# A four-layer graph network kernel: first stage written out, its two products swapped, sums copied once, first edge rows loaded earlier

**Profile.** How to read it: one execution, slowest core, us unless ns; L and a number is a source line. 1 busy time by engine, 2 the same in 40 slices (tenths; PEclk the granted TensorE clock), 3 DMA queues, 4 the chain that set the end, 5 groups by cost and what they waited for, 6 DMA issues and landing times.

```text
span 2924.0 us, 51935 instructions
## 1 busy us (share of the span) xinstructions
PE 2405.2 (82%) x18584; PEld 1913.3 (65%) x18584; DVE 1973.8 (68%) x3870; ACT 1021.2 (35%) x1659; POOL 1318.1 (45%) x1379
## 2 busy tenths in 40 slices
PE   7786777777779999999999955778777877778787
PEld 6675666666668888888777745555555555555554
DVE  8897999999983433343444446677777777777775
ACT  0004666666660000000111124444544445444444
POOL 1382000000006774771000037777777777777750
PEclk9999999999999999999999977899999999999999
DMA  3016555655559998997666634666666666666654
GB/s 84 8 23 156 224 218 222 233 220 218 226 207 348 343 340 291 330 325 277 238 238 238 239 124 133 184 203 199 201 199 208 203 200 200 198 206 202 203 178 124
DMA packets 231496, 614.98 MB, mean 210 GB/s; under 512 B 62908, under 2 KB 160022, under 8 KB 202304
## 3 DMA queue, kind: packets, MB, share of 16 engines
q1 hardware_dynamic: 158832, 403.92, 40.3%
q0 software_dynamic: 58416, 148.17, 16.7%
q10 hardware_dynamic: 14112, 61.02, 5.9%
HBM read 518.02 MB, written 95.80 MB: 210 GB/s over the span
## 4 chain that ended last, share of the span: by engine, by line
PE 48%; ACT 20%; DVE 13%; issue 8%; DMA 3%; POOL 3%; ACTq 3%; DVEq 1%; POOLq 0%; SPq 0%
PE acc L1715 12%; PE pair L1762 7%; ACT r_l L838 6%; PE acc L1728 5%; DVE sc L1271 4%; PE acc L1661 4%; ACT r_zq L782 4%; PE pair L1779 4%; ACT r_l L840 3%; PE psA L1599 3%; POOL r_rows L706 2%; DVE r_rows L1269 2%; ACTq L765 2%; PE pair L1681 1%; PE pair L1798 1%
## 5 line engine op out<-in xcount | busy, mean ns | idle before, releaser
L706 POOL DMA_INDIRECT r_rows<-kv_tab,idx_cur x882 | 835.1, 947 | 274.0 <-issue 272.5
L1715 PE MATMUL acc<-r_zq,r_rows 128*128 128x256 f16 x3920 | 433.3, 273 | 6.3 <-DMA r_rows<-adj 4.4
L1715 PEld LDWEIGHTS acc<-r_zq,r_rows 128*128 128x128 bf16 x3920 | 384.5, 98 | 52.2 <-issue 4.6
L696 POOL DMA_INDIRECT r_oh<-z_tab,src_all x324 | 316.1, 975 | 135.0 <-issue 101.6
L1762 PE MATMUL pair<-r_zq,r_l 128*128 128x128 f32 x1764 | 239.5, 291 | 157.1 <-DVE r_rows L1269 88.2
L1779 PE MATMUL pair<-r_oh,r_w 128*128 128x512 bf16 (+1 forms) x1716 | 363.6, 367 | 0.0
L782 ACT CAST r_zq<-pair 128x784 bf16<-128x784 f32 x392 | 305.6, 836 | 163.9 <-PE pair L1681 163.4
L1762 PEld LDWEIGHTS pair<-r_zq,r_l 128*128 128x128 f32 x1764 | 216.9, 198 | 190.3 <-DVE r_rows L1269 108.0
L688 POOL DMA_DIRECT2D z_tab<-r_zq x49 | 26.4, 539 | 614.6 <-DVE r_zq L1079 614.6
L1836 PE MATMUL acc<-r_rows,r_oh 128*128 128x136 f32 x1764 | 228.7, 291 | 87.1 <-DVE r_rows L1283 87.1
L1728 PE MATMUL acc<-r_zq,r_rows 128*128 128x256 f16 x2401 | 293.6, 273 | 1.9 <-DVE r_zq L1079 1.9
(11 more groups left out here) (229 smaller groups left out, 3628.7 us busy)
## 6 DMA issues: line engine op xcount, KB each, us to landing
r_rows<-adj SPq DMA_DIRECT2D x129, 1568.0 KB
adj<-r_zq SPq DMA_DIRECT2D x49, 1568.0 KB, 5.4
r_oh<-adj SPq DMA_DIRECT2D x132, 512.0 KB, 4.3
r_rows<-in_edge_attr ACTq DMA_DIRECT2D x49, 1152.0 KB, 5.7
r_tab<-drow_tab SPq DMA_DIRECT2D x49, 576.0 KB, 4.4
r_rows<-kv_tab,idx_cur POOLq DMA_INDIRECT x882, 3.2
r_rows<-adj SPq DMA_DIRECT2D x12, 640.0 KB, 4.4
kv_tab<-store POOLq DMA_DIRECT2D x49, 128.0 KB, 6.1
```

The lines of the kernel that those rows point to most:

```text
L696: pool.indirect_dma_start(zrows[:, n % 2, k, :], None, z_tab[t], bass.IndirectOffsetOnAxis(ap=src_all[:, w, k:k + 1], axis=0)).then_inc(s_ ...
L706: pool.indirect_dma_start(rows[:, w.mod(2), k * D2:(k + 1) * D2], None, kv_tab, bass.IndirectOffsetOnAxis(ap=idx_cur[:, w.mod(2), k:k + 1] ...
L1715: m = mm(acc[:, G % 2, 0:D2], aslot[:, d % 3, s, :], z[:, s, :], start=(s == 0), stop=(s == NW - 1))
```

**Starting point.**

| what | value |
|---|---|
| median of 3 runs | 2927.53 us (2925.74 to 2928.43) |
| the profiled execution | 2925.7 us, span 2924.0 us, granted TensorE clock 0.979 |
| busy over the span | PE 2405.2 us (82%), DVE 1973.8 (68%), ACT 1021.2 (35%), POOL 1318.1 (45%) |
| 150 to 600 us, in the first stage from about 225 on | of 450 us: PE 345.0, DVE 397.4, ACT 245.9, POOL 90.4 |
| 1060 to 1700 us, propagation | of 640 us: PE 627.2, DVE 265.8, ACT 38.8, POOL 209.5 |
| 1800 to 2924 us, mostly attention | of 1124 us: PE 882.9, DVE 811.1, ACT 511.2, POOL 774.8 |

**Task.**

```python
x = _layernorm(x + _L0_gnn_ref(x, edge_index, edge_attr_128, ...))   # first stage
x = _layernorm(x + _L1_gnn_ref(x, W, src, dst))                      # three propagation steps
x = _layernorm(x + _L2_gnn_ref(x, Wq, bq, Wk, bk, Wv, bv, edge_index))  # attention
x = _layernorm(x + _L3_gnn_ref(x, edge_index, edge_attr_128, ...))

def _L0_gnn_ref(x, edge_index, edge_attr, W1, b1, gamma, beta, prelu_a, W2, b2):
    summed = segment_sum(edge_attr, col);  cnt = segment_sum(1, col)
    agg = summed / maximum(cnt, 1)
    h = concatenate([x, agg]) @ W1 + b1
    h = (h - mean(h)) * rsqrt(var(h) + 1e-05) * gamma + beta
    h = where(h >= 0, h, prelu_a * h)
    return h @ W2 + b2
```

**Patch.** The 44 passes of the loop are written out on every engine that runs them, and pass 48 with them (`range(4, NW)`). On TensorE the x product and the product of the sums go from behind block 3 to ahead of block 8, behind the output product; the wait for ScalarE's copies is ahead of both. ScalarE copies the sums of a window once, into the table `ST` that is kept for the last layer, and TensorE reads them there; the same copy goes in attention (`l2_end`). The two roots go from ahead of the fifth copy (`q == 4`) to ahead of the fourth (`q == 3`). The load of window 0's edge rows is issued before the copies of the first half of the tables. The counts of the semaphore `s_tc` follow.

```diff
--- before.py
+++ after.py
@@ -157,10 +157,8 @@
     body(W(0, 3, 0), W(0, 2, 0), W(0, 1, 0))
     if tables_ready is not None:
         tables_ready()
-    with eng.Fori(0, (NW - 5) // 2) as i:
-        for h in range(2):
-            body(W(i, h + 4, 2), W(i, h + 3, 2), W(i, h + 2, 2))
-    body(W(0, NW - 1, 0), W(0, NW - 2, 0), W(0, NW - 3, 0))
+    for v in range(4, NW):
+        body(W(0, v, 0), W(0, v - 1, 0), W(0, v - 2, 0))
     body(None, W(0, NW - 1, 0), W(0, NW - 2, 0))
     body(None, None, W(0, NW - 1, 0))
 
@@ -488,9 +486,9 @@
                  (X[0:LAST, NW - 1, :], A["x"][(NW - 1) * P:N, :])]
         N_CONST = 12
 
-        TP1, TC1, MM1, VAR1, H1 = 3 * NW, 3 * NW, NW, 2 * NW, NW
-        TP2, TC2, MM2, VAR2, H2 = 5 * NW, 5 * NW, 3 * NW, 3 * NW, 3 * NW
-        TP3, TC3, MM3, VAR3, H3 = 6 * NW, 7 * NW, 4 * NW, 4 * NW, 4 * NW
+        TP1, TC1, MM1, VAR1, H1 = 3 * NW, 2 * NW, NW, 2 * NW, NW
+        TP2, TC2, MM2, VAR2, H2 = 5 * NW, 4 * NW, 3 * NW, 3 * NW, 3 * NW
+        TP3, TC3, MM3, VAR3, H3 = 6 * NW, 5 * NW, 4 * NW, 4 * NW, 4 * NW
 
         def at_window(t, w):
             return t[:, bass.ds(w.v, 1), :].rearrange("p a d -> p (a d)")
@@ -618,6 +616,7 @@
                         sp.dma_start(of_round(dst_ap, r),
                                      A[name][bass.ds(first, CHUNK)].rearrange("(p k) -> p k", p=P)).then_inc(g_win, 16)
                 sp.wait_ge(g_tab, 1)
+                sp.wait_ge(s_ea[0], 16)
                 rounds(sp, load_round)
 
                 def load_features(r):
@@ -750,22 +749,24 @@
             copy(tot[:, :], psB[0:NW, 0:WB]).then_inc(s_totc, 1)
             act.wait_ge(s_clip, 1)
             nc.scalar.activation(clip[:, :, :], clip[:, :, :], ACT.Sqrt).then_inc(s_sqrt, 1)
-            def copy_tables(half):
-                for n, (table, a, b) in enumerate(TABLE_COPIES):
-                    act.wait_ge(s_ct, half * 4 + n + 1)
-                    at = (half * HALF + a) * CB
-                    copy((comb_t, lo_t)[table][:, at:at + (b - a) * CB], (psA if n % 2 == 0 else acc[:, 0, :])[:, 0:(b - a) * CB]).then_inc(s_ctc, 1)
-            copy_tables(0)
-            act.wait_ge(s_fold, 1)
-            copy(l3_m[:, :], psA[:, 0:D]).then_inc(s_foldc, 1)
-            copy(l3_v[:, :], psA[:, D:2 * D]).then_inc(s_foldc, 1)
-
             def load_edges(w):
                 act.wait_ge(s_edge, w.v + 1)
                 first = act.value_load(first_i[0:1, bass.ds(w.v, 1)], min_val=0, max_val=E - CHUNK)
                 act.dma_start(ea[:, w.mod(2), :, :].rearrange("p k d -> p (k d)"),
                               A["edge_attr_128"][bass.ds(first, CHUNK), :].rearrange("(p k) d -> p (k d)", p=P)
                               ).then_inc(s_ea[w.mod(2)], 16)
+
+            def copy_tables(half):
+                for n, (table, a, b) in enumerate(TABLE_COPIES):
+                    act.wait_ge(s_ct, half * 4 + n + 1)
+                    at = (half * HALF + a) * CB
+                    copy((comb_t, lo_t)[table][:, at:at + (b - a) * CB], (psA if n % 2 == 0 else acc[:, 0, :])[:, 0:(b - a) * CB]).then_inc(s_ctc, 1)
+            act.wait_ge(s_first, 3)
+            load_edges(W(0, 0, 0))
+            copy_tables(0)
+            act.wait_ge(s_fold, 1)
+            copy(l3_m[:, :], psA[:, 0:D]).then_inc(s_foldc, 1)
+            copy(l3_v[:, :], psA[:, D:2 * D]).then_inc(s_foldc, 1)
 
             def hidden_std(n):
                 act.wait_ge(s_var, n)
@@ -795,11 +796,9 @@
                     copy(xT[:, :], psB[:, D2 + D:2 * D2]).then_inc(s_tc, 1)
                     if summed:
                         act.wait_ge(s_edge, e.v + 1 + CREDIT)
-                        copy(sT[:, :], acc[:, e.mod(2), 0:P]).then_inc(s_tc, 1)
                         copy(at_window(ST, e), acc[:, e.mod(2), 0:P]).then_inc(s_tc, 1)
                     else:
                         copy(sT[:, :], at_window(ST, e)).then_inc(s_tc, 1)
-                        act.sem_inc(s_tc, 1)
                 if w is not None:
                     act.wait_ge(s_abf, w.v + 1)
                 for q in range(WB // EV):
@@ -808,9 +807,9 @@
                         copy(hneg, psA[:, D2:2 * D2]).then_inc(s_xw, 1)
                     if w is not None and q == 1 and (w.unroll or w.rest < NW - 1):
                         load_edges(w.plus(1))
-                    if f is not None and q == 4:
+                    if f is not None and q == 3:
                         std_of(f.v * 2 + 2)
-                    if e is not None and q == 4:
+                    if e is not None and q == 3:
                         hidden_std(e.v * 2 + 1)
                     if e is not None and q == 6:
                         hidden_halves(e)
@@ -843,8 +842,11 @@
                 if root:
                     std_of(VAR2 + w.v + 1)
                 act.wait_ge(s_tp, TP2 + w.v + 1)
+                if not root:
+                    copy(xT[:, :], psA[:, 0:P]).then_inc(s_tc, 1)
+                    return
+                copy(sT[:, :], at_window(ST, w)).then_inc(s_spare, 1)
                 copy(xT[:, :], psA[:, 0:P]).then_inc(s_tc, 1)
-                copy(sT[:, :], at_window(ST, w)).then_inc(s_tc, 1)
 
             def l2(w, e, c, j, ahead):
                 if w is not None:
@@ -886,7 +888,6 @@
                 std_of(VAR3 + w.v + 1)
 
             def usual_case():
-                load_edges(W(0, 0, 0))
                 skewed_twice(act, l0, lambda: copy_tables(1))
                 for w in range(NW):
                     act.wait_ge(s_z, NW + w + 1)
@@ -1662,10 +1663,16 @@
                 if b == K:
                     m.then_inc(s_edge, 1)
 
-            def l0(w, e, f, tables=None):
+            def l0(w, e, f, tables=None, general=False):
                 for b in range(WB):
+                    if e is not None and b == QB:
+                        pe.wait_ge(s_tc, e.v * 2 + 2)
                     if f is not None and b == QB:
                         l0_out(f)
+                    if e is not None and b == QB:
+                        mm(psA[:, D2:2 * D2], xT[:, :], w1a, start=True, stop=False)
+                        mm(psA[:, D2:2 * D2], ones3[:, :], bias3[:, 0:D2], start=False, stop=True)
+                        mm(psA[:, 0:D2], sT[:, :] if general else ST[:, e.v, :], w1b, start=True, stop=True).then_inc(s_mm, 1)
                     if e is not None and b == 3 * QB:
                         l0_turn(e, None)
                     if w is not None and b == WB // 2:
@@ -1682,11 +1689,6 @@
                                start=True, stop=True)
                         if b % EV == EV - 1:
                             m.then_inc(s_blk, 1)
-                    if e is not None and b == 3:
-                        pe.wait_ge(s_tc, e.v * 3 + 3)
-                        mm(psA[:, D2:2 * D2], xT[:, :], w1a, start=True, stop=False)
-                        mm(psA[:, D2:2 * D2], ones3[:, :], bias3[:, 0:D2], start=False, stop=True)
-                        mm(psA[:, 0:D2], sT[:, :], w1b, start=True, stop=True).then_inc(s_mm, 1)
                 if tables is not None:
                     tables()
                 if w is None:
@@ -1839,17 +1841,17 @@
                     expand(w.plus(1), 0)
                     expand(w.plus(1), 1)
                 if e is not None:
-                    l2_end(e, e)
+                    l2_end(e, e, general=False)
                 if c is not None:
                     for g in PARTS_OF[j][2:]:
                         sum_piece(c, g)
 
-            def l2_end(w, G):
+            def l2_end(w, G, general=True):
                 pe.wait_ge(s_h, H2 + w.v + 1)
                 turn(psA[:, 0:P], xs[:, :], ident[:, :]).then_inc(s_tp, 1)
-                pe.wait_ge(s_tc, TC2 + w.v * 2 + 2)
+                pe.wait_ge(s_tc, TC2 + w.v + 1)
                 mm(psB[:, 0:D], xT[:, :], l3_w1a[:, :], start=True, stop=False)
-                mm(psB[:, 0:D], sT[:, :], l3_m[:, :], start=False, stop=True).then_inc(s_mm, 1)
+                mm(psB[:, 0:D], sT[:, :] if general else ST[:, w.v, :], l3_m[:, :], start=False, stop=True).then_inc(s_mm, 1)
 
             def l3_turn(e):
                 pe.wait_ge(s_h, H3 + e.v + 1)
@@ -1866,10 +1868,8 @@
                 l0(W(0, 1, 0), W(0, 0, 0), None, lambda: turn_tables(1))
                 l0(W(0, 2, 0), W(0, 1, 0), W(0, 0, 0))
                 l0(W(0, 3, 0), W(0, 2, 0), W(0, 1, 0))
-                with pe.Fori(0, (NW - 5) // 2) as i:
-                    for h in range(2):
-                        l0(W(i, h + 4, 2), W(i, h + 3, 2), W(i, h + 2, 2))
-                l0(W(0, NW - 1, 0), W(0, NW - 2, 0), W(0, NW - 3, 0))
+                for v in range(4, NW):
+                    l0(W(0, v, 0), W(0, v - 1, 0), W(0, v - 2, 0))
                 l0(None, W(0, NW - 1, 0), W(0, NW - 2, 0))
                 l0(None, None, W(0, NW - 1, 0))
                 propagate_mixed(0, zp[0])
@@ -1921,7 +1921,7 @@
 
                 def l0_window(w, G):
                     l0_turn(None, w)
```

(2 more changed lines are left out.)

**After the run.** Slower: a run takes 1.2% more time than it did.

| kernel | median | lowest to highest |
|---|---|---|
| before | 2927.98 us (4 runs) | 2925.74 to 2930.16 |
| changed | 2962.19 us (4 runs) | 2958.97 to 2971.26 |

The ratio is 1.0122, 95% interval 1.0098 to 1.0145: the change makes the kernel slower by about 34 us.

What follows compares the result with a forecast made beforehand. The prediction took the first stage's ScalarE-TensorE cycle to set the end. Its terms, +26 (product order, net of the dropped copy), -20 (loop written out), -8 (edge rows) and -2 (attention), sum to -4 us: 2924 us, range 2904 to 2942.

Steps and rivals of the forecast that it cites:

- Where the change acts: First stage, 49 windows of nearly 13 us: one ScalarE-TensorE cycle sets the end; VectorE, 88% busy, does not end its waits.
- The output product ahead of the x product: First stage: output product's matmuls enter the cycle, 0.7 to 0.8 us; net of the dropped copy +0.55 a window, +26 us.
- Writing the loop out: First-stage loop: straight-line periods of 12.00 and 12.60 us against 12.74; mean gain 0.44 us for 45 windows, -20 us.
- way to the other side: First stage: the 12.00 us period was chance, written-out windows save only 0.14 us; sum +10 us, 2938 us.
- One copy of the sums: First stage: dropped copy gives back 0.17 us a window; attention: at most 8 us, taken as -2 us.
- Edge rows ahead of the tables: Window 0's edge rows: loading them earlier ends TensorE's one wait of 10.0 us for them; counted as -8 us.
- Roots ahead of the fourth copy: ScalarE's roots, moved earlier, only fill its idle time and shorten a VectorE wait: 0 us.

**Why the prediction was wrong.**

The prediction was 2924 us, no change that matters, in a range of 2904 to 2942. Measured were 2962 us, 1.2% slower. The main cause is the place of the x product behind the output product: with this one thing undone the changed kernel takes 2894.6 us, 1.1% less than the kernel before, and with this one thing done to the kernel before it takes 2999.4 us, 2.4% more. The 67.6 us between 2962.2 and 2894.6 are about 39 us of longer passes (48 of 0.81 us), which the prediction had nearly right, and 28 us that TensorE loses at a lower granted clock, for which it had no term.

- **Where the change acts.** The prediction read the first stage as a cycle between ScalarE and TensorE (copies of x and the sums, x product, its copy, load of the edge rows' number, evacuation, blocks 12 to 15 and the feature sums), with VectorE off it at 88% busy. That held: in every kernel the length of a pass at full clock follows what is put into this cycle or taken out.
- **The output product ahead of the x product.** The prediction put 0.7 to 0.8 us a pass into the cycle for it, 0.72 in its sum. It is 0.81 us at full clock, in both directions: 13.55 instead of 12.74 us in the kernel before, 13.24 instead of 12.43 us in the changed one. This step was right, and 4 us short over 48 passes.
- **The granted clock.** This is the step that failed: it was missing. The prediction took every matmul at the length that it had in the kernel before, whose clock was 1.00 from 300 to 850 us, and had no term for a lower one. But with the output product ahead of the x product, that product no longer fills TensorE's wait behind the x product. Ahead of block 12 of the 32 count blocks TensorE idles 2.2 us instead of 1.3, while ScalarE copies the x product, loads the row number and evacuates. In 22 periods of 48 the granted clock falls from 1.00 to 0.50 in this wait or within 0.25 us behind it; then the 11 feature sums behind it take up to 4.75 instead of 2.48 us, and the pass 14.5 to 16.3 instead of 13.24. In the profiled execution that makes 41 us. That idle time there is the cause was shown by filling it: with 8 useless matmuls a pass in this wait the clock was 1.00, no pass was stretched, and the median was 2934 us, 28 us less. Filling it shortens this wait and with it TensorE's idle time in a pass as a whole, which is 2.3 to 2.7 us in the kernels whose clock held, 3.0 to 3.4 us in undisturbed passes of the two whose clock fell, and 1.2 us with the wait filled; no run shows which of the two counts. The Trainium skill, "TensorE: Matmul & The Clock Gate", section "A second HAM failure mode: psum-queue depth-cycling", describes a kernel whose frequent short idle times between groups of matmuls let the clock swing between its two levels; this trace agrees on the swing, with 0.50 for 5.6 us and 0.99 behind it, here behind one wait of 2.2 to 2.5 us a pass.
- **Writing the loop out.** The prediction took the mean of two straight-line periods, 12.00 and 12.60 us, and so 0.44 us a pass, 20 us in all. Alone it gives 12.60 us a pass, 0.14 less than the loop, and 2922.6 us, so about 6 us (for the 44 passes of the loop; the prediction counted 45). The 12.00 us belonged to the one pass behind the tables, in which only 1.07 us lie between the copy of the x product and the next evacuation, against 1.67 us in the pass behind it. The prediction named this case, with 2938 us, as its way to the other side; without the clock it would have been the nearer one.
- **One copy of the sums.** 0.17 us a pass in the first stage was right: 12.60 us in the written-out kernel, 12.43 with the rest of the change but the products in their old order. In attention it was put at 2 of at most 8 us; it is all 8.2 us (1114.2 to 1106.0 us), since TensorE waits there for the last of the two copies in nearly every window (26.5 to 16.3 us in all). The three kernels with both copies take 1114.2 to 1115.2 us there, the three with one 1105.4 to 1106.0.
- **Edge rows ahead of the tables.** Put at 8 us, measured 11.3: the wait of 10.0 us for them is gone. No run had this alone, but the first copy of an x product starts at 240.3 to 241.1 us in the three kernels that have it and at 252.0 to 253.1 us in the three that don't.
- **Roots ahead of the fourth copy.** Put at zero. No run had them alone; the 0.17 us a pass that came with them and the dropped copy are what the copy's own row gives, which leaves nothing for them.

With its sizes put right, and without the clock, the sum would have been about 24 us for the passes (48 of 0.50 us), less 11 for the edge rows and 8 in attention: +5 us, 2933 us. That this is only 9 us from the 2924 predicted is partly luck: the predicted gain from writing out was 14 us too large, those from attention and the edge rows 6 and 3 us too small. What remains of the measured +34 us is the clock, which the filled wait gave back at 28 us in the medians. Between the two profiled executions it is 42 us (2969.6 and 2927.7 us of span), but one is the slowest of its four and the other the fastest of its ten. That the number of stretched passes differs from execution to execution is not shown, as one of each kernel was profiled; the mean granted clocks of the changed kernel's four, 0.963 at 2971.3 us and 0.965 to 0.966 at 2959.0 to 2962.3 us, fit it.

**What to carry to other kernels.**

When a change moves work on TensorE, add up not only the cycle but also the idle time that TensorE is left with in each pass, its longest wait first: here a stage whose clock was 1.00 lost it in part when one wait grew from 1.3 to 2.2 us, and the matmuls behind that wait then took up to 1.9 times what their rows said. Of two products that wait for the same copy, form the one first whose result an engine waits for, and keep the other to fill the wait behind it. A straight-line pass next to a loop tells what writing out is worth only if several of them agree.

**What was not expected of the hardware.**

TensorE was busy 431.5 of 550 us in the stage both with a clock of 1.00 and with 0.92, so the busy share doesn't show the loss; the granted clock and the count of matmuls do. With waits of 1.1 to 1.4 us ahead of block 12 (the kernel before, the same written out, and the changed kernel with its products put back) the clock stayed at 1.00 from 300 to 850 us; with waits of 2.2 to 2.5 us it fell in 13 to 22 periods of 48; and with 2.2 us of which matmuls filled all but 0.4 to 0.7 it stayed at 1.00. Where it fell, it mostly did so while TensorE was still idle, so that the next matmuls began at the lower level. Which passes fall, and where between 1.4 and 2.2 us this begins, no run here shows.
